# Four layers over one adjacency matrix: the last layer's first group taken ahead of the bank copies, the bias as a column, the centring folded into a matmul, and two edits at the panels

## The chip, the cores and the metric

One core of a Trainium2 chip runs the whole program. The metric is device time in microseconds (us). The kernel before takes 1125.97 us, the median of three runs (1125.43 to 1126.74). What this measurement can tell from no change is about 0.2%, or 2.3 us.

## What is computed

x is 5120 x 64 and adj 5120 x 5120, both float32. Four layers share adj. Each adds its output to x and normalises every row (layernorm without scale).

```
L0: e = x + c * (diag * x @ W);  h = adj @ (adj.T @ e)
    x = LN(x + LN(h) * gamma + beta + x)
L1: deg = adj.sum(0) + 1;  z = (x @ W1) / sqrt(deg)
    x = LN(x + relu((adj.T @ z + z) / sqrt(deg) + b1))
L2: x = LN(x + 1 - 0.1 * x - 0.01 * sum(x * (adj @ x), axis=1))
L3: s = x @ W3; mask = adj != 0; w = 0.5 ** (nonzeros of the row after this column), the last 100 only
    x = LN(x + (w * mask) @ s + b3)
```

## The kernel before

**Two passes over adj.** A pass (s = 0 for L0, s = 1 for L1 and L2) reads adj in 20 panels of 256 columns. For a panel p TensorE does the first half (80 rows of L494: adj.T @ e into the bank `tacc`), VectorE turns the panel in ten groups of 32x32 blocks (`turn_quads`, L1051) and after eight of them copies the sum out (`take`, L1045), ScalarE clears the bank (`clear_tacc`, L798), TensorE turns the sum back (L520), VectorE reads it into `tv` (L1086 or, with L1's and L2's arithmetic, L1195 to L1214), and ScalarE spreads `tv` over the four partition quadrants into `trep` by twelve copies of 32 x 128 (`spread`, L814, the tile xT in a row). The second half (`second_half`, L536 and L549) then adds adj @ (that panel's rows): eight blocks c = 0 to 7, each of 8 wide matmuls (`quad_adds`) and 8 narrow ones (`extra_adds`). The source quadrant of block c is x = c mod 4. The second half of panel p is issued behind the first half of panel p+1, and needs `tacc` cleared after block c = 1. VectorE turns panel p only when TensorE has released the buffer with `quad_used`, at the end of a second half. In the first pass VectorE also makes 0/1 masks of the panel (L1059), which SyncE stores, and ScalarE sums degrees (L825).

**End of a pass.** `last_adds` is the second half of the last panel. The narrow matmuls stand first and signal `bank_done`, ScalarE copies their banks out (`extra_out`), the wide ones follow and signal again, and ScalarE and VectorE copy the main banks (`main_out`). `turn_group(s, 0)`, which turns the first of five groups of eight row blocks, stands after block `turn_at`.

**Groups of L2.** L2's end (product with x, row sum, subtraction, centring, squares, variance, root, scaling) and L3's projection run for five groups i = 0 to 4 (`order(1)`), as a software pipeline: `due(n, T)` says which group has its stage T at step n = 8i + T - LEAD. Steps below zero run ahead of the last layer, the others are spread over its first 40 steps. GpSimd does the subtraction (L454) and the squares (L460); VectorE the rest.

**Last layer.** Four row groups r of 1280 rows, 40 steps n each. A step: TensorE counts nonzeros with two mask matmuls per chunk c (512, 512, 256 columns; L736 `rest`, L738 `upto`), ScalarE turns counts into exponents (L957), VectorE casts them to weights (L1338), and TensorE weighs (`weigh`, L703, the previous step's weights). `weigh` of group i's steps needs `v_ready[2]`, VectorE's low half of the projected group (L1282). When all five groups are turned, GpSimd adds the bias to all of xb in one instruction (L463), and xb goes to `ez` by DMA as the residual. The sums of row group r are copied out (`sums_out`), turned back by TensorE (`turn_out`, L473) and normalised by VectorE in eight pieces spread over steps (`finish`); after the last row group the pieces run in a row, unhidden.

Of the kernel before, what the change touches and what calls it, by code (L numbers as in the profile page):

```python
# [23 lines left out]
P = 128  # L24
# [19 lines left out]
def resnorm_kernel(nc, x, adj, W_u, diag_u, par_u, W_i, diag_i, par_i, gamma, beta, W1, b1, W3, b3, out):  # L44
# [15 lines left out]
    TAKE = 8  # L60
    BACK_AT = 1
# [16 lines left out]
    with ctx:  # L78
# [33 lines left out]
        def weights(n, c):  # L112
# [10 lines left out]
        rows = sb("rows", [P, 4, F])  # L123
        par = sb("par", [P, 4])
# [35 lines left out]
        trep_ready = [sem(f"trep_ready{s}") for s in range(2)]  # L160
# [15 lines left out]
        xb3_ready = sem("xb3_ready")  # L176
# [45 lines left out]
        FSTEPS, FROOT = 8, 5  # L222
# [5 lines left out]
        LEAD = 2 * KB  # L228
        (T_TURN, T_PRODUCT, T_OUTER, T_MEAN, T_CENTER, T_VAR, T_ROOT, T_INVERSE, T_END, T_XT, T_XT_OUT,
         T_XW, T_HIGH, T_LOW) = 0, 1, 2, 3, 4, 6, 7, 8, 10, 11, 12, 13, 14, 15  # L230

        def due(n, d):

            i, off = divmod(n + LEAD - d, KB)
            return [i] if off == 0 and 0 <= i < NB else []
# [45 lines left out]
        def _(sp):  # L281
# [28 lines left out]
            for i, v in ((2, b1), (3, b3)):  # L310
                sp.dma_start(rows[:, i, :], v.rearrange("(a n) -> a n", a=1).broadcast_to([P, F])).then_inc(in_late, 16)
# [37 lines left out]
            sp.wait_ge(xb3_ready, 1)  # L349
# [19 lines left out]
        def _(pool):  # L369
            pool.memset(W2[:, :, :], 0.0).then_inc(made_zero, 1)  # L370
            pool.memset(ident[:, :], 0.0).then_inc(ident_ready, 1)
# [24 lines left out]

            bc, mean = rows[:, 1, :], sm[:, 5, 0:1]
# [3 lines left out]
            pool.wait_ge(beta_mean, 2)  # L401
            for b in range(NB):
# [45 lines left out]

            for n in range(-LEAD, K):
                for i in due(n, T_OUTER):  # L450
                    b, w = order(1)[i], hg[i % 2][:, :, :]
                    pool.wait_ge(outer_ready, i + 1)
                    outer = sm[:, 6, b * KB:(b + 1) * KB].rearrange("p (n a) -> p n a", a=1).broadcast_to([P, KB, F])
                    pool.tensor_tensor(w, xb[:, b * KB:(b + 1) * KB, :], outer, ALU.subtract).then_inc(less_outer, 1)  # L454
                for i in due(n, T_CENTER):
                    w = hg[i % 2][:, :, :]
                    pool.wait_ge(cen_ready, NB + i + 1)
                    if i:
                        pool.wait_ge(var_ready, NVARS0 + i)
                    pool.tensor_tensor(junk[:, :, :], w, w, ALU.mult).then_inc(sq3_ready, 1)  # L460

            pool.wait_ge(xt_done[2], NB)
# [6 lines left out]
        def _(pe):  # L469
# [84 lines left out]
            def operands_are_there(s, p):  # L554
# [5 lines left out]
                pe.wait_ge(trep_ready[s], p + 1)  # L560
# [29 lines left out]
            def last_adds(s, turn_at):  # L590
# [3 lines left out]
                extra_adds(s, par_, range(C), False, True).then_inc(bank_done[s], 1)  # L594
                for c in range(C):
                    last = quad_adds(s, par_, c, False, True)
                    if c == turn_at:
                        turn_group(s, 0)
                last.then_inc(bank_done[s], 1)

            def first_pass():
# [12 lines left out]
                last_adds(0, 3)  # L614
# [12 lines left out]
            def second_pass():  # L627
# [4 lines left out]
                last_adds(1, 1)  # L632
# [73 lines left out]
            def turn_out(r, c, dst):  # L706

                pe.wait_ge(oT_ready[c], r + 1)
                for q in range(FB[c]):
                    last = turned(dst[:, q * P:(q + 1) * P], hT[:, c * BANK + q * P:c * BANK + (q + 1) * P])  # L710
                last.then_inc(o_back, 1)

            def groups_step(n):
# [4 lines left out]
                for i in due(n, T_XT):  # L718
                    if i == 0:
                        pe.wait_ge(hT_ready[1], 3)  # L720
                        pe.wait_ge(hT_ready_v[1], 2)
# [660 lines left out]
```

## Time and profile before

| | us |
|---|---|
| median of 3 runs | 1125.97 |
| the profiled execution, its own time | 1125.32 |
| its span, first to last instruction | 1123.4 |
| TensorE busy | 1059.8 (94%) |
| VectorE busy | 907.8 (81%) |
| ScalarE busy | 649.0 (58%) |
| GpSimd busy | 70.6 (6%) |
| chain that ended last: TensorE's share | 87% |
| chain that ended last: VectorE's share | 7% |

The busy shares are means over stages. The stages by the trace: start to 34 us, first pass to 402, normalisation and projections to 438, second pass to 809, first group of L2 to 827, last layer to 1108, tail. In a row, an idle time in brackets is that of the engine just before the instruction, and the name behind the arrow is who ended it.

### The profile page before, as it was taken

To read this page: it belongs to the slowest core of one execution; us is meant where nothing else is said; L and a number is where in the kernel's file an instruction comes from. 1 tells how busy PE (TensorE), PEld (TensorE's weight loads), DVE (VectorE), ACT (ScalarE), POOL (GpSimd) and SP (SyncE) were. 2 spreads that over 40 slices of the span, in tenths; PEclk is the share of its full clock that TensorE was granted. 3 is DMA by queue.
4 is the path that set the end of the run, shared out by engine and by line. 5 is a ranking of instruction groups with operands and counts; after the bars stand their busy time and mean duration, and the time that the engine had idled before them with its cause. 6 is when DMAs were issued, how large, how long until landed. Compare 5 with 4: busy or idle time off the path is not lost.

```text
span 1123.4 us, 41956 instructions
## 1 busy us (share of the span) xinstructions
PE 1059.8 (94%) x16520; PEld 683.7 (61%) x16520; DVE 907.8 (81%) x1539; ACT 649.0 (58%) x1606; POOL 70.6 (6%) x139
## 2 busy tenths in 40 slices
PE   7789999999999978999999999999679899999995
PEld 6566666666666656556666666666446565655653
DVE  5979999999999974568787887878289768778786
ACT  2676778787878743232323232332257688888784
POOL 3000000000000001010101010110021100000000
PEclk9899999999999989999999999999979999999998
DMA  9999999999999607788898989895830296444301
GB/s 275 350 323 309 356 363 361 360 363 360 366 358 367 220 12 234 254 255 283 280 306 276 311 273 314 274 298 187 162 74 1 63 219 141 95 94 94 70 0 24
DMA packets 267019, 261.87 MB, mean 233 GB/s; under 512 B 26285, under 2 KB 266965, under 8 KB 266965
## 3 DMA queue, kind: packets, MB, share of 16 engines
q1 hardware_dynamic: 266000, 261.00, 76.5%
q8 instruction: 33, 0.54, 0.2%
q10 hardware_dynamic: 964, 0.15, 0.1%
q14 instruction: 22, 0.17, 0.1%
HBM read 232.28 MB, written 27.53 MB: 231 GB/s over the span
## 4 chain that ended last, share of the span: by engine, by line
PE 87%; DVE 7%; ACT 2%; issue 2%; ACTq 0%; POOL 0%; DVEq 0%; POOLq 0%
PE ps L494 29%; PE ps L536 25%; PE ps L703 8%; PE ps L736 7%; PE ps L738 7%; PE ps L549 7%; DVE at L1051 3%; PE ps L487 1%; PE ps L520 1%; PE ps L473 1%; ACT ez L780 1%; DVE wr L1338 1%; DVE hT L1059 1%; PE ps L647 0%; ACT at L957 0%
## 5 line engine op out<-in xcount | busy, mean ns | idle before, releaser
L1051 DVE STREAM_TRANSPOSE at<-nat 128x1024 f32<-128x1024 f32 x380 | 436.7, 1209 | 49.2 <-PE ps L549 49.2
L494 PE MATMUL ps<-nat,ez 128*64 128x256 f32 x3200 | 359.6, 383 | 2.8 <-issue 2.3
L536 PE MATMUL ps<-at,xT 32*64 32x512 f32 x3840 | 336.1, 598 | 2.7 <-issue 2.7
L536 PE MATMUL ps<-at,tv 32*64 32x512 f32 x1280 | 326.1, 598 | 0.0
L494 PEld LDWEIGHTS ps<-nat,ez 128*64 128x64 f32 x3200 | 231.6, 138 | 117.4 <-issue 9.8
L957 ACT ACTIVATE at<-ps 128x512 int16<-128x512 f32 (+1 forms) x480 | 218.2, 529 | 60.7 <-PE ps L738 60.4
L1338 DVE CAST wr<-at 128x512 fp32r<-128x512 bf16 (+1 forms) x480 | 176.7, 400 | 57.4 <-ACT at L957 37.6
L825 ACT ACTIVATE work<-at 128x1280 bf16<-128x1280 f32 x154 | 193.3, 1256 | 0.5
L814 ACT ACTIVATE xT<-tv 32x128 f32<-32x128 f32 x480 | 147.5, 307 | 37.0 <-DVE tv L1214 31.4
L549 PEld LDWEIGHTS ps<-at,xT 32*64 32x64 f32 x3840 | 123.1, 133 | 57.4 <-issue 55.7
L536 PEld LDWEIGHTS ps<-at,xT 32*64 32x64 f32 x3840 | 118.3, 132 | 43.5 <-issue 43.1
L703 PE MATMUL ps<-wr,s 128*128 128x512 f32 (+1 forms) x480 | 133.0, 385 | 3.2 <-DVE wr L1338 3.2
L736 PE MATMUL ps<-nat,rest 128*128 128x512 fp8e4 (+1 forms) x384 | 133.3, 347 | 0.0
L549 PE MATMUL ps<-at,xT 32*64 32x128 f32 x3840 | 126.9, 273 | 6.5 <-issue 6.5
L738 PE MATMUL ps<-nat,upto 128*128 128x512 fp8e4 (+1 forms) x384 | 124.6, 345 | 0.0
L549 PE MATMUL ps<-at,tv 32*64 32x128 f32 x1280 | 116.5, 273 | 6.8 <-ACT ps L798 4.1
L549 PEld LDWEIGHTS ps<-at,tv 32*64 32x64 f32 x1280 | 104.5, 133 | 26.9 <-ACT ps L798 15.7
L798 ACT ACTIVATE ps<-ident 128x256 f32<-128x256 f32 x40 | 15.5, 388 | 174.6 <-DVE tT L1045 174.6
L536 PEld LDWEIGHTS ps<-at,tv 32*64 32x64 f32 x1280 | 96.4, 132 | 29.9 <-issue 29.4
L1059 DVE TENSOR_SCALAR hT<-at 128x2560 fp8e4<-128x2560 f32 x80 | 114.0, 1488 | 0.4
L703 PEld LDWEIGHTS ps<-wr,s 128*128 128x128 f32 x480 | 79.0, 190 | 12.5 <-DVE wr L1338 4.1
L736 PEld LDWEIGHTS ps<-nat,rest 128*128 128x128 bf16 x384 | 37.5, 98 | 49.0 <-issue 19.0
(139 smaller groups left out, 667.4 us busy)
## 6 DMA issues: line engine op xcount, KB each, us to landing
nat<-in_adj SPq DMA_DIRECT2D x390, 512.0 KB, 7.1
mask_t<-hT SPq DMA_DIRECT2D x80, 320.0 KB, 7.1
nat<-mask_t SPq DMA_DIRECT2D x64, 320.0 KB, 6.9
at<-mask_t SPq DMA_DIRECT2D x16, 320.0 KB, 10.0
xa<-in_x SPq DMA_DIRECT2D x5, 256.0 KB, 4.6
ez<-xb SPq DMA_DIRECT2D x16, 80.0 KB, 2.2
out_x<-xa SPq DMA_DIRECT2D x16, 80.0 KB, 2.1
W<-in_L_gnn_W_u ACTq DMA_DIRECT2D x2, 16.0 KB, 3.6
```

The costliest lines, as they stand in the source:

```text
L494: return mm(tacc[h * F:(h + 1) * F, 0:PW], ez[:, k, :], nat[:, k, :], start=opens, stop=(k >= K - 2), skip_group_check=True)
L536: last = mm(hacc[h * F:(h + 1) * F, q * BANK:(q + 1) * BANK], x_of_quadrant(par_, q, x, j), cols[:, h, :, :], start=(first and c == 0), st ...
L549: last = mm(extra[q][h * F:(h + 1) * F, :], x_of_quadrant(par_, q, x, j), cols, start=(first and c == 0), stop=(last_panel and c == C - 1) ...
L703: mm(acc[c], s2[:, K - 1 - n, :], weights(n, c), start=(n == 0), stop=(n == K - 1), skip_group_check=True).then_inc(w_used, 1)
L736: mm(cnt[c], rest[:, :], mask[(n - 1) // KB][:, KB - 1 - (n - 1) % KB, cols], start=False, stop=False, skip_group_check=True)
L738: mm(cnt[c], upto[:, :], mask[n // KB][:, KB - 1 - n % KB, cols], start=(n == 0), stop=False, skip_group_check=True).then_inc(cnt_done, 1)
L814: last = nc.scalar.activation(trep[par_][q * QP:(q + 1) * QP, x, :, :], tv[par_][x * QP:(x + 1) * QP, :, :], copy)
L825: nc.scalar.activation(slot, quad[par_][:, c, :, :], copy, accum_out=degq[:, bass.ds(p, 1), c]).then_inc(deg_done, 1)
L957: nc.scalar.activation(wbits[c][n % 2], cnt[c], ACT.Relu).then_inc(bits_ready, 1)
L1051: V.transpose(quad[par_][:, :, GK * grp:GK * (grp + 1), :].rearrange("p c k a -> p k c a"), nat[:, GK * grp:GK * (grp + 1), :].rearrange(" ...
L1059: V.tensor_scalar(mstage[m].rearrange("p (c k a) -> p c k a", c=2, k=K), quad[par_][:, 2 * m:2 * m + 2, :, :], 0.0, None, ALU.not_equal, s ...
L1338: V.tensor_copy(weights(n, c), wbits[c][n % 2].bitcast(BF16)).then_inc(w_ready, 1)
```

## The change

Five things, all in one diff.

1. **Spread by source quadrant.** The twelve copies go x by x, with a semaphore for each x, and TensorE waits for quadrant x at block c = x. In `last_adds` the narrow and wide matmuls of x = 0 and 1 come before the narrow ones of x = 2 and 3.
2. **Panel 1 of the first pass.** `take` stands after four turned groups, the read of `tv` after seven.
3. **First group of L2 ahead of the bank copies.** Row means of all of xb are taken once after the pass. The group's chain is written out on VectorE (with the subtraction) and ScalarE (with the squares) before `main_out`; `turn_x` of the group stands before `turn_group(1, 1)`, and its projection after the counts of step 0. LEAD goes from 16 to 11 and the stages get new steps. GpSimd does subtraction and scaling of groups 1 to 4, ScalarE their squares.
4. **Bias and centring.** b3 becomes a column added in `sums_out`; L463 is gone. `turn_out` multiplies with `halves` (128 x 64, both halves' centring matrices stacked) instead of turning, so that `finish` has five pieces instead of eight. `finish_last` is written for the tail with squares on ScalarE.
5. **Start.** GpSimd adds beta to xb behind all of `make_e` instead of beside it.

```diff
-    LEAD = 2 * KB
-    (T_TURN, T_PRODUCT, T_OUTER, T_MEAN, T_CENTER, T_VAR, T_ROOT, T_INVERSE, T_END, T_XT, T_XT_OUT,
-     T_XW, T_HIGH, T_LOW) = 0, 1, 2, 3, 4, 6, 7, 8, 10, 11, 12, 13, 14, 15
+    LEAD = 11
+    (T_TURN, T_PRODUCT, T_OUTER, T_CENTER, T_SQUARE, T_VAR, T_ROOT, T_INVERSE, T_XT, T_XT_OUT,
+     T_XW, T_HIGH, T_LOW) = -2, 0, 1, 3, 4, 5, 6, 6, 8, 9, 9, 10, 11
...
 def second_half(s, p, par_, back_of, first=False):
     operands_are_there(s, p)
     for c in range(C):
+        if c < XS:
+            spread_is_there(s, p, c)
...
 def last_adds(s, turn_at):
-    extra_adds(s, par_, range(C), False, True).then_inc(bank_done[s], 1)
-    for c in range(C):
+    for x in range(XS):
+        spread_is_there(s, NP - 1, x)
+        adds = extra_adds(s, par_, (x, x + XS), False, True)
+        if x < XS - 2:
+            quad_adds(s, par_, x, False, True)
+    adds.then_inc(bank_done[s], 1)
+    for c in range(XS - 2, C):
         last = quad_adds(s, par_, c, False, True)
         if c == turn_at:
             turn_group(s, 0)
...
-    last_adds(0, 3)
+    last_adds(0, 4)
...
-    last_adds(1, 1)
+    last_adds(1, 3)
+    turn_x(2, 0, order(1)[0], xb, turn[0])
+    pe.wait_ge(hT_ready[1], 3)
+    pe.wait_ge(hT_ready_v[1], 2)
     turn_group(1, 1)
...
 def turn_out(r, c, dst):
     for q in range(FB[c]):
-        last = turned(dst[:, q * P:(q + 1) * P], hT[:, c * BANK + q * P:c * BANK + (q + 1) * P])
+        last = mm(dst[:, q * F:(q + 1) * F], hT[:, c * BANK + q * P:c * BANK + (q + 1) * P], halves[:, :],
+                  start=True, stop=True)
...
 ScalarE, spread:
-    for q in range(Q):
-        for x in range(XS):
+    for x in range(XS):
+        for q in range(Q):
             if x != q:
                 last = ...
-    last.then_inc(trep_ready[s], 1)
+        last.then_inc(trep_ready[s][x], 1)
...
 VectorE, first_panel:
-    turn_quads(0, p, par_, range(TAKE))
+    turn_quads(0, p, par_, range(TAKE_1 if isinstance(p, int) else TAKE))
     take(0, p)
-    after = NG - 1 if isinstance(p, int) and p == 0 else NG
+    after = NG - 1 if isinstance(p, int) and p == 0 else TAKE_1 + 3 if isinstance(p, int) else NG
...
 ScalarE, end of the second pass:
     extra_out(1)
+    squares_of_w3(0)
+    root(NVARS0, order(1)[0] * KB, KB)
     main_out(1, (2, 0))
+    turned_out(2, 0, turn[0][:, :])
...
 VectorE, end of the second pass:
+    product(0)
+    outer_sum(0)
+    less_mean(0)
+    sum_and_variance(0)
+    inverse_root(NVARS0, order(1)[0] * KB, KB)
+    V.tensor_tensor(group(xb, order(1)[0]), ...).then_inc(x_ready[2], 1)
     main_out(1, (2, 0))
...
 GpSimd:
-    pool.tensor_tensor(xb[:, :, :], xb[:, :, :],
-                       rows[:, 3, :].rearrange("p (a f) -> p a f", a=1).broadcast_to([P, K, F]),
-                       ALU.add).then_inc(xb3_ready, 1)
...
 sums_out:
-    nc.scalar.activation(hT[:, 0:BANK], acc[0], copy).then_inc(oT_ready[0], 1)
+    nc.scalar.activation(hT[:, 0:BANK], acc[0], ACT.Identity, bias=bias3).then_inc(oT_ready[0], 1)
```

What the program's order shows at three places follows; line numbers of the kernel before and of the changed one differ by some.

VectorE in panels 0 and 1 of the first pass, before (STREAM_TRANSPOSE turns groups of `nat`, COPY tT is `take`, TENSOR_REDUCE tv the read, TENSOR_SCALAR hT the masks of a panel):

```order
L1059 TENSOR_SCALAR hT<-at 128x2560 x4
L1095 TENSOR_REDUCE dg<-ident 128x32
L1051 STREAM_TRANSPOSE at<-nat 128x4x8x32 x8
L1045 COPY tT<-ps 128x256
L1051 STREAM_TRANSPOSE at<-nat 128x4x8x32 x2
L1086 TENSOR_REDUCE tv<-ps 128x128
```

and in the changed kernel:

```order
L1087 TENSOR_SCALAR hT<-at 128x2560 x4
L1123 TENSOR_REDUCE dg<-ident 128x32
L1079 STREAM_TRANSPOSE at<-nat 128x4x8x32 x4
L1073 COPY tT<-ps 128x256
L1079 STREAM_TRANSPOSE at<-nat 128x4x8x32 x3
L1114 TENSOR_REDUCE tv<-ps 128x128
L1079 STREAM_TRANSPOSE at<-nat 128x4x8x32 x3
```

The copy moved ahead of four turned groups, the read ahead of three.

TensorE between the last wide matmul of the second pass and the first weighing, before (ident,hT is `turn_group`, ident,xb `turn_x`, W,xT the projection):

```order
L473 MATMUL ps<-ident,hT 128x128 x4
L473 MATMUL ps<-ident,xb 128x128 x4
L487 MATMUL ps<-W,xT 128x128 x4
L738 MATMUL ps<-nat,upto 128x512 x2
L738 MATMUL ps<-nat,upto 128x256
L473 MATMUL ps<-ident,hT 128x128 x4
```

and in the changed kernel:

```order
L477 MATMUL ps<-ident,xb 128x128 x4
L477 MATMUL ps<-ident,hT 128x128 x4
L753 MATMUL ps<-nat,upto 128x512 x2
L753 MATMUL ps<-nat,upto 128x256
L491 MATMUL ps<-W,xT 128x128 x4
L751 MATMUL ps<-nat,rest 128x512
```

The turning of the first group moved ahead of the second turn_group, the projection behind the first counts.

VectorE around the low half of group 1 in row group 0, before (CAST wr are the weights of a step, s<-ps,s the low half, RECIPROCAL starts an inverse root):

```order
L1338 CAST wr<-at 128x512 x2
L1338 CAST wr<-at 128x256
L1282 SCALAR_TENSOR_TENSOR s<-ps,s 128x8x64
L1338 CAST wr<-at 128x512 x2
L1338 CAST wr<-at 128x256
L1000 RECIPROCAL sm<-sm 128x8
```

and in the changed kernel:

```order
L1390 CAST wr<-at 128x512 x2
L1390 CAST wr<-at 128x256
L1390 CAST wr<-at 128x512 x2
L1390 CAST wr<-at 128x256
L1300 TENSOR_TENSOR work<-work,sm 128x512
L1311 SCALAR_TENSOR_TENSOR s<-ps,s 128x8x64
L1390 CAST wr<-at 128x512 x2
```

The low half moved from behind the casts of step 7 to behind those of step 8, and the centring of the next group now stands directly ahead of it.

## Rows read from the trace of the kernel before

**Rows 1.** Windows: busy us and count by engine, clock, DMA share.
```profile
100.00:200.00 100.00, 100.00 (x1993) 65.07 (x1979) 96.10 (x88) 80.94 (x165) 0.00 (x0) 1.00 1.07 355
600.00:700.00 100.00, 100.00 (x2082) 64.40 (x2085) 80.89 (x130) 29.51 (x102) 9.33 (x25) 1.00 0.93 297
```

**Rows 2.** Timeline of three engines, panels 1 and 2 of the first pass.
```profile
48.03 0.19 ACT L825 ACTIVATION_READ_ACCUMULATOR work<-at 128x1 f32 x1
50.28 0.39 ACT L798 ACTIVATE ps<-ident 128x256 f32<-128x256 f32 x1 [2.06 <-DVE tT L1045]
50.72 0.32 PE L549 MATMUL ps<-at,tv 32*64 32x128 f32 x1 [4.15 <-ACT ps L798]
61.49 9.13 DVE L1051 STREAM_TRANSPOSE at<-nat 128x1024 f32<-128x1024 f32 x8 [3.00 <-PE ps L549]
```

**Rows 3.** Windows of 2 us after two of TensorE's waits.
```profile
52.00:54.00 2.00, 2.00 (x32) 1.21 (x24) 2.00 (x3) 1.09 (x4) 0.00 (x0) 0.50 1.11 350
796.00:798.00 2.00, 2.00 (x91) 2.00 (x85) 0.00 (x0) 0.00 (x0) 0.00 (x0) 0.50 1.09 220
```

**Rows 4.** Timeline of TensorE at the end of the first pass.
```profile
396.48 1.16 PE L647 MATMUL ps<-center,hT 128*128 128x128 f32 x8
...
402.08 0.33 PE L622 MATMUL ps<-degq,dg 128*32 128x40 f32 x8
404.11 1.13 PE L647 MATMUL ps<-center,hT 128*128 128x128 f32 x8 [1.71 <-DVE hT L1126]
```

**Rows 5.** Timeline of three engines, second pass into last layer.
```profile
791.48 3.81 ACT L814 ACTIVATE xT<-tv 32x128 f32<-32x128 f32 x12 [1.55 <-DVE tv L1214]
795.43 0.29 PE L549 MATMUL ps<-at,tv 32*64 32x128 f32 x1 [2.66 <-ACT xT L814]
809.11 1.42 DVE L1126 COPY hT<-ps 128x256 f32<-128x256 f32 x4 [17.67 <-PE ps L536]
819.52 0.68 DVE L1277 TENSOR_TENSOR xb<-work,sm 128x512 f32<-128x512 f32 x1
820.35 1.09 PE L473 MATMUL ps<-ident,xb 128*128 128x128 f32 x4 [9.70 <-DVE xb L1277]
827.49 0.82 PE L703 MATMUL ps<-wr,s 128*128 128x512 f32 x3
```

**Rows 6.** Timeline around the bias addition, steps 28 to 31.
```profile
878.90 5.59 POOL L463 TENSOR_TENSOR xb<-xb,rows 128x2560 f32<-128x2560 f32 x1 [10.19 <-PE ps L473]
879.91 6.54 DVE L1338 CAST wr<-at 128x512 fp32r<-128x512 bf16 x6 [0.98 <-ACT at L957]
884.83 1.44 PE L703 MATMUL ps<-wr,s 128*128 128x512 f32 x3 [3.25 <-DVE wr L1338]
887.76 0.41 PE L736 MATMUL ps<-nat,rest 128*128 128x512 fp8e4 x1
...
888.80 0.83 PE L703 MATMUL ps<-wr,s 128*128 128x512 f32 x3
...
890.48 0.82 PE L703 MATMUL ps<-wr,s 128*128 128x512 f32 x3
```

**Rows 7.** Timeline of casts on VectorE, without and beside a GpSimd instruction.
```profile
829.43 1.12 DVE L1338 CAST wr<-at 128x512 fp32r<-128x512 bf16 x3
831.42 1.42 POOL L454 TENSOR_TENSOR work<-xb,sm 128x512 f32<-128x512 f32 x1 [7.55 <-DVE sm L1258]
831.86 1.81 DVE L1338 CAST wr<-at 128x512 fp32r<-128x512 bf16 x3
```

**Rows 8.** Timeline of 128x128 matmuls, and of the tail.
```profile
835.84 1.05 PE L487 MATMUL ps<-W,xT 128*128 128x128 f32 x8
...
1110.38 1.31 PE L473 MATMUL ps<-ident,hT 128*128 128x128 f32 x10 [0.69 <-ACT hT L968]
1111.07 1.62 DVE L1305 TENSOR_REDUCE work<-ps 128x256 f32<-128x512 f32 x3 [0.32 <-PE ps L473]
...
1118.61 0.82 DVE L1328 TENSOR_TENSOR xa<-work,sm 128x640 f32<-128x640 f32 x1
```

More of the change, by code:

```diff
@@ L944, in groups_step @@
                     turned_out(2, i, turn[i % 2][:, :])
[L945 removed]
+                for i in ([0] if n == 0 else due(n, T_HIGH)):
                     act.wait_ge(xw_done[2], i + 1)
@@ L1239, in _, with product @@
             done[0] = before + (NP - 2) * X2_LINKS
+            dve.wait_ge(x2_kept, 2 * NP)
+            link(V.tensor_reduce(sm[:, 0, 0:K], xb[:, :, :], AX_X, ALU.add))
+            link(V.tensor_scalar(sm[:, 0, 0:K], sm[:, 0, 0:K], 1.0 / F, None, ALU.mult))
+            def product(i):
+                b, w = order(1)[i], hg[i % 2][:, :, :]
+                src = turned_group(1, i)
+                if i >= 2:
+                    dve.wait_ge(x_ready[2], i - 1)
+                V.tensor_tensor(by_half(w), src, by_half(group(xa, b)), ALU.mult).then_inc(h_read, 1)
+                dve.wait_ge(h_read, i + 1)
@@ new lines, in outer_sum @@
+            def outer_sum(i):
+                b, w = order(1)[i], hg[i % 2][:, :, :]
+                mean, outer = (sm[:, c, b * KB:(b + 1) * KB] for c in (0, 6))
+                link(V.tensor_reduce(outer, w, AX_X, ALU.add))
+                ins = V.tensor_scalar(outer, outer, R_CONST, None, ALU.mult)
+                if i == 0:
+                    link(ins)
+                    link(V.tensor_tensor(w, group(xb, b), over_f(outer, KB), ALU.subtract))
+                else:
+                    ins.then_inc(outer_ready, 1)
+                    dve.wait_ge(outer_ready, i)
+                link(V.tensor_tensor(mean, mean, outer, ALU.subtract))
@@ L1286, in _, with finish @@
+                for i in ([0] if n == 0 else due(n, T_LOW)):
+                    low_half(i)
             for n in range(-LEAD, 0):
                 groups_step(n)
-            def finish(r, c, i, whole=False):
-                n = RB if whole else FB[c]
-                at_ = 0 if whole else SLOT[c]
-                blk = bass.ds(r * RB + F0[c], n)
-                o = work[:, at_:at_ + n, :] if whole else hg[0][:, at_:at_ + n, :]
-                sq = work[:, RB:2 * RB, :] if whole else hg[1][:, at_:at_ + n, :]
-                mean, ss = sm[:, 0, at_:at_ + n], sm[:, 1, at_:at_ + n]
+            def finish(r, c, i):
+                n, at_, blk = FB[c], SLOT[c], bass.ds(r * RB + F0[c], FB[c])
+                o, sq = hg[0][:, at_:at_ + n, :], hg[1][:, at_:at_ + n, :]
@@ L1298, in finish @@
                 if i == 0:
-                    if not whole and c == 2:
+                    if c == 2:
                         dve.wait_ge(y_ready, r * NC + 1)
-                    for cc_ in (range(NC) if whole else (c,)):
-                        src = (turn[0], turn[1], cnt[0] if whole else turn[0])[cc_]
-                        dst = o[:, F0[cc_]:F0[cc_] + FB[cc_], :] if whole else o
-                        dve.wait_ge(o_back, r * NC + (cc_ + 1 if whole else (1, 2, 3)[cc_]))
-                        ins = V.tensor_reduce(dst, src[:, 0:CW[cc_]].rearrange("p (q h f) -> p q f h", h=2, f=F), AX_X, ALU.add)
-                        if not whole:
-                            ins.then_inc(o_read, 1)
```

190 lines of the change are left out of this document (99 added, 91 removed).

## The prediction

> **What bounds the kernel now.** I read the page's 40 slices first, then the waits, then timelines wherever TensorE stands still. The windows [rows 1] show two steady stages. In the first pass TensorE is busy 100 of 100 us and VectorE 96, with the DMA engines full; in the second TensorE is busy all the time and VectorE 81. Nothing in the change makes these panels shorter. A panel there is a loop (turned groups, take, clearing, rest of the second half, release of the buffer), and the copies of the spread are long done when TensorE comes to them. So the time lies in the places between. Five have an idle TensorE or a late partner: panels 1 and 2 of the first pass [rows 2], the end of the first pass [rows 4], the end of the second [rows 5], the bias addition [rows 6] and the tail [rows 8]. The last layer is TensorE's: a step takes 890.48 - 888.80 = 1.68 us [rows 6], of which the casts need 1.12 [rows 7].
>
> **Early emptying of panel 1's bank.** TensorE waits 4.15 us for ScalarE's clearing [rows 2], which waits for the take behind eight turned groups. Behind four, the take comes 4 x 1.14 = 4.6 us earlier (eight take 9.13), at some 45.7. ScalarE is then in the degree sums of panel 0 and free at 48.22, so the clearing starts at 48.25 instead of 50.28: TensorE gains 2.0 us. Behind the wait stands a stretch at half clock, 0.50 in the window from 52 to 54 [rows 3]. If the shorter wait spares it, TensorE gains some 2 more. VectorE, which waited 3.00 us for TensorE's release and began panel 2 at 61.49 [rows 2], was itself free at 58.49. Its own order costs it 0.6, since it now waits for the bank's turning inside panel 1. It starts panel 2 at 59.1, a gain of 2.4. Panel 2's take then no longer waits for TensorE's late first half, worth about 1 more, and from then on the loop has its old length. Term: -3.5; bounds -2.4 and -5.5 (if TensorE's whole 4.15 and the half clock go, less what VectorE needs).
>
> **End of the first pass.** The spread's quadrants bring nothing: TensorE comes to `last_adds` when the copies are done. turn_group(0, 0) stood behind extras and four wide blocks, and stands now behind five. Between 396.48 and 402.08 [rows 4] lie the turn_group with its second half (2.0 us) and four wide blocks, so a block is 0.9. ScalarE's squares and VectorE's root follow from it, VectorE's bank copies stand behind these, and TensorE already waits 1.71 us for them at 404.11 [rows 4]. It all comes 0.9 later. Term: +0.9; bounds 0 and +1.0.
>
> **Second pass into the last layer, the main term.** TensorE waits 2.66 us for the last of twelve copies, to 795.43; they run from 791.48 for 3.81 [rows 5]. By quadrant the first three are done at 792.45, before TensorE asks at 792.77. The others come each 0.95 later, while a block with its narrow ones keeps it 1.4. So the wait goes, and with it the half clock from 796 [rows 3]. From 792.8, four wide blocks at 0.9, eight narrow at about 0.25 and the turn_group at 0.66 end at 799.0. Then comes the group's chain. Before, it ran from the end of the bank copies (809.11 + 1.42 = 810.5) to 819.52 + 0.68 = 820.2, 9.7 us [rows 5]. From that go three instructions of the second group (1.6), the mean's reduction and scaling (0.9), and, for two GpSimd operations with hand-overs replaced by one on VectorE and one on ScalarE, 0.9; one small one comes in (0.2). That leaves 6.5 to 6.8, so the scaled group is there at 805.8. ScalarE's bank copies lie beside it. VectorE's 1.42 come now behind it, to 807.2, and hold up turn_group(1, 1), while turn_x uses the time. TensorE has stood for 2 to 3.5 us, and I take half clock for what follows: turn_group to 808.2, counts of step 0 to 809.4, projection 2.0, ScalarE's high half 0.65. VectorE has in its queue, ahead of the low half, product and sum of group 1, the casts, and the centring of group 1, which waits for GpSimd. Low half at 813.5, first weighing at 813.6 against 827.49 [rows 5]: 13.9 earlier. At full clock it would be 15.4; with another us of waiting for GpSimd and a late bank copy 12. Term: -13.9.
>
> **Bias addition.** GpSimd's L463 takes 5.59 us and six casts beside it 6.54 in place of 2.24. TensorE waits 3.25 and then runs its weighing in 1.44 instead of 0.83 [rows 6]. Without it the next counts would begin 4.9 us before 887.76: 881.3 (884.83 less 3.25, and the wait's hand-over) + 0.6 of weighing + 1.0 of projection. The column costs nothing: `sums_out` has as many instructions of as many elements. Term: -4.9; bounds -3.3 (the wait alone) and -5.1.
>
> **Rest of row group 0.** Here the order speaks against the change. The low half of group i is now behind the casts of step 8i, and for i = 1 to 3 behind the centring of the next group (third order piece). TensorE asks for it in the very next weighing. Casts end some 0.3 us ahead of that, so it waits 0.68 + 0.68 + 0.1 - 0.3 = 1.15 three times and 0.5 once: 3.9. In return the short waits for the scaled group (0.32, three times) go, since GpSimd has a step for it. Term: +2.9; bounds +1 and +8, the upper if GpSimd's eight instructions also stop TensorE. Beside such an instruction of 1.42 us three casts took 1.81 instead of 1.12 [rows 7], 0.7 more, which the 0.56 us free in a step nearly covers. The Trainium skill (SBUF — State Buffer, Who interferes with whom) states the harder rule: whoever issues first holds the shared pair for its whole instruction and the other fully blocks. By it each cast step would lose up to the whole 1.42. Rows 6 agree with it better than rows 7.
>
> **turn_out.** Ten transposes cost 1.31 us, 0.13 each, and a 128x128 matmul of W 1.05 / 4 = 0.26 [rows 8]. The new one has the same weights with 64 columns: between 0.13 and 0.26, I take 0.18, since its stream is half but its weight load whole. On TensorE's path in three row groups: 3 x 10 x 0.05. Term: +1.5; bounds 0 and +3.9. The five pieces of `finish` for eight change nothing, as VectorE's work there lies beside TensorE's.
>
> **Tail.** VectorE's reads start at 1111.07 and its last product ends at 1118.61 + 0.82 = 1119.43 [rows 8]. Gone are the mean's reduction and scaling, the centring, the squares on VectorE and one pass of reading, four of 0.82 and one of 0.2. Two squares of ScalarE hide behind the other chunks; the third (0.3 with hand-over) doesn't, nor 0.7 for slower matmuls. The fused reads take as long as the old. 1119.43 becomes 1115.6. Term: -3.8; bounds -2.5 and -4.2.
>
> **GpSimd's beta addition** moves out of make_e's way, but TensorE's first half there ends when it did, so I take nothing, at most -0.6.
>
> **Sum.** -3.5 + 0.9 - 13.9 - 4.9 + 2.9 + 1.5 - 3.8 = -20.8. The profiled execution took 1125.32 (span 1123.4), 0.65 below the median: 1104.5, and within 0.7 of that for a median.
>
> **Rivals.**
> - *More goes than I count* (clock stays full into step 0, 1.5; panels gain 5.5; VectorE catches up so that row group 0 loses 1 only): 1104.5 - 1.5 - 2 - 1.9 = 1099. For it: in every place I took the dearer clock. Against: TensorE does stand before turn_x, as it did before.
> - *VectorE and GpSimd bind row group 0*: eight instructions of GpSimd in the casts' way at 0.7 to 1.4 each, 5.6 to 11 instead of being covered: 1104.5 + 5.6 = 1110, up to 1115. By the Trainium skill's rule on the shared pair (SBUF — State Buffer, Who interferes with whom), taken at its word, it would be the upper one. For it: rows 6. Against: before, as many stood there, and rows 7 is what one did.
> - *The masks bind*: their loads begin at 792.8 whatever the change does. If the first came only where the old counts began, the main term would be the lost waits of the tail end alone, some 3 us: 1115. Against: the old trace shows no wait for a mask at 824, and only the first of five has to be there at 808.
> - *Slower*: the split semaphores stretch the loop of every panel, since TensorE now asks four times in a second half. 38 steady panels at 0.62 us each would eat 23 us and give 1127 or more; 0.55 is where it breaks even. Against: the copies are done several us before, and a satisfied wait beside 0.9 us of matmuls has cover.
>
> **How the numbers follow.** Forecast 0.58, more 0.16, row group bound 0.14, masks 0.04, slower 0.03, anything else 0.05. The likeliest gives 1104.5. 1098.5 to 1111 takes in the first two and the lower half of the third. About 0.2% (2.3 us) is what a measurement can tell. All cases but the slower and part of the last are faster by more than that: faster 0.94, same 0.02, slower 0.04.
>
> **What would show it.** Right if the new profile has panel 2's first turned group at 59, the last turn of the second pass before 800 with full clock from 793, turn_x near 806, the first weighing near 813.6 less the 2.6 gained before, no wait at steps 28 to 31, TensorE waits of about 1 us for the low half at steps 9, 17 and 25, and matmuls of turn_out at 0.18. The chain there is what makes or breaks the forecast: if it takes 10 us and not 6.8, the result is 1108; if casts of 1.8 us come with TensorE waits in most steps, it is the second rival.

## The result and the profile after

The changed kernel takes 1110.56 us (median of 4 runs, 1109.25 to 1111.25) against 1126.36 (4 runs, 1125.43 to 1127.95): a ratio of 0.9866, interval 0.9849 to 0.9882. Run again with other kernels it took 1109.93 (5 runs), 0.9846 (0.9824 to 0.9869). The forecast was 1104.5: it took 20.8 us off, and 15.8 came off. The profiled execution took 1111.18 us, with a span of 1109.5 against 1123.4.

The start of the page of the changed kernel: the span, then busy time, share and instructions of each engine.

```profile
span 1109.5 us, 42005 instructions
PE 1060.6 (96%) x16560; PEld 685.2 (62%) x16560; DVE 884.8 (80%) x1494; ACT 653.1 (59%) x1614; POOL 60.4 (5%) x138
```

**First pass.** Timelines of VectorE, ScalarE and TensorE of the changed kernel, the counterparts of [rows 2, 4]: start, duration, engine, line, operation, and in brackets the idle time before it with what ended it.

```profile
59.05 1.24 DVE L1079 STREAM_TRANSPOSE at<-nat 128x1024 f32<-128x1024 f32 x1
381.05 0.39 ACT L812 ACTIVATE ps<-ident 128x256 f32<-128x256 f32 x1 [1.03 <-DVE tT L1073]
403.90 2.04 PE L664 MATMUL ps<-center,hT 128*128 128x128 f32 x8 [2.56 <-DVE hT L1154]
```

Panel 2 starts 2.4 us earlier, as forecast (59.1), and the last clearing comes 1.6 earlier (381.05 for 382.67). But TensorE comes out of its wait for the bank copies at nearly the old time (403.90 for 404.11): it waits 2.56 us there instead of 1.71, and the eight matmuls behind it take 2.04 instead of 1.13 [rows 4]. A second profile of the same program (experiment 10) starts panel 2 only here:

```profile
60.88 2.37 DVE L1079 STREAM_TRANSPOSE at<-nat 128x1024 f32<-128x1024 f32 x2 [1.49 <-ACT work L839]
```

**Second pass into the last layer.** ScalarE's last spread, then TensorE and VectorE, in place of [rows 5].

```profile
789.76 3.85 ACT L828 ACTIVATE xT<-tv 32x128 f32<-32x128 f32 x12 [1.55 <-DVE tv L1242]
796.31 0.66 PE L477 MATMUL ps<-ident,hT 128*128 128x128 f32 x4
...
803.80 1.12 PE L477 MATMUL ps<-ident,xb 128*128 128x128 f32 x4 [3.22 <-DVE xb L1320]
805.17 1.09 PE L477 MATMUL ps<-ident,hT 128*128 128x128 f32 x4 [0.26 <-issue]
811.11 0.85 PE L720 MATMUL ps<-wr,s 128*128 128x512 f32 x3 [0.51 <-DVE s L1311]
```

```profile
797.07 0.69 DVE L1279 TENSOR_TENSOR work<-ps,xa 128x512 f32<-128x512 f32 x1 [3.00 <-PE ps L477]
803.05 0.69 DVE L1320 TENSOR_TENSOR xb<-work,sm 128x512 f32<-128x512 f32 x1
```

The wait of 2.66 us for the last copy is gone. The group's chain runs from 797.07 to 803.05 + 0.69 = 803.74, 6.7 us where 6.5 to 6.8 were counted. From the start of the last spread to the first weighing 811.11 - 789.76 = 21.35 us pass, before 827.49 - 791.48 = 36.01 [rows 5].

**Row group 0.** TensorE around the first projection and the next low half.

```profile
818.28 0.82 PE L720 MATMUL ps<-wr,s 128*128 128x512 f32 x3
...
820.37 0.83 PE L720 MATMUL ps<-wr,s 128*128 128x512 f32 x3
821.91 1.16 PE L491 MATMUL ps<-W,xT 128*128 128x128 f32 x8 [0.71 <-ACT xT L808]
...
823.90 0.82 PE L720 MATMUL ps<-wr,s 128*128 128x512 f32 x3
...
825.58 0.83 PE L720 MATMUL ps<-wr,s 128*128 128x512 f32 x3
...
828.28 0.84 PE L720 MATMUL ps<-wr,s 128*128 128x512 f32 x3 [0.77 <-DVE s L1311]
```

And what ends those two waits, on ScalarE and VectorE:

```profile
821.24 0.62 ACT L808 ACTIVATE xT<-ps 128x512 f32<-128x512 f32 x1
826.94 0.69 DVE L1300 TENSOR_TENSOR work<-work,sm 128x512 f32<-128x512 f32 x1
827.54 0.68 DVE L1311 SCALAR_TENSOR_TENSOR s<-ps,s 128x512 fp32r<-128x512 f32 x1
```

Read the distance from weighing to weighing. It is 1.68 us in a bare step. With the projection it is 823.90 - 820.37 = 3.53, where the old kernel had 2.56. With the low half behind the centring it is 828.28 - 825.58 = 2.70. The first repeats four times, the second three times. Between first and last weighing lie 811.11 to 1096.68, 285.57 us; before it was 280.36, and there the bias addition was still inside.

**turn_out and the tail.** TensorE's group of the halves' matmuls from 876 us on (busy us, mean ns), and the tail's ten with their weight loads, for [rows 8].

```profile
L727 PE MATMUL ps<-halves,hT 128*128 128x64 f32 x80 | 10.1, 275 | 0.8 <-ACT hT L994 0.8
```

```profile
1099.31 2.31 PEld L727 LDWEIGHTS ps<-halves,hT 128*128 128x128 f32 x20 [1.01 <-ACT hT L994]
1099.31 2.44 PE L727 MATMUL ps<-halves,hT 128*128 128x64 f32 x20 [0.78 <-ACT hT L994]
...
1102.00 1.19 DVE L1378 TENSOR_REDUCE sm<-work 128x4 f32<-128x256 f32 x3
```

Ten matmuls take 2.44 us, 0.24 each, and each counts two records of matmul and two of weight load, where a transpose counts one of each. From the last weighing to the end of the span it is 1109.5 - 1096.68 = 12.8 us, before 15.55.

### The profile page after: what moved, and what is told of

It is laid out like the page before. It is cut to its first block, busy times and chain, and to the rows that moved or that the text cites. A ratio compares the mean times of both kernels' runs of the same rounds, so it can differ in the third digit from the quotient of the medians.

```text
span 1109.5 us, 42005 instructions
## 1 busy us (share of the span) xinstructions
PE 1060.6 (96%) x16560; PEld 685.2 (62%) x16560; DVE 884.8 (80%) x1494; ACT 653.1 (59%) x1614; POOL 60.4 (5%) x138
## 4 chain that ended last, share of the span: by engine, by line
PE 90%; ACT 4%; DVE 3%; issue 2%; ACTq 0%; POOL 0%; DVEq 0%; POOLq 0%
PE ps L498 31%; PE ps L540 25%; PE ps L720 8%; PE ps L751 7%; PE ps L753 7%; PE ps L553 7%; PE ps L491 1%; ACT at L983 1%; PE ps L524 1%; ACT work L839 1%; PE ps L477 1%; PE ps L727 1%; PE ps L664 1%; PE ps L689 0%; ACT ez L794 0%
## 5 line engine op out<-in xcount | busy, mean ns | idle before, releaser
L1390 DVE CAST wr<-at 128x512 fp32r<-128x512 bf16 (+1 forms) x480 | 171.0, 387 | 82.3 <-ACT at L983 60.5
L553 PEld LDWEIGHTS ps<-at,xT 32*64 32x64 f32 x3840 | 122.4, 131 | 58.8 <-issue 55.9
L540 PEld LDWEIGHTS ps<-at,xT 32*64 32x64 f32 x3840 | 117.6, 131 | 40.3 <-issue 40.0
```

Source lines behind the costliest of these rows:

```text
L540: last = mm(hacc[h * F:(h + 1) * F, q * BANK:(q + 1) * BANK], x_of_quadrant(par_, q, x, j), cols[:, h, :, :], start=(first and c == 0), st ...
L553: last = mm(extra[q][h * F:(h + 1) * F, :], x_of_quadrant(par_, q, x, j), cols, start=(first and c == 0), stop=(last_panel and c == C - 1) ...
L1390: V.tensor_copy(weights(n, c), wbits[c][n % 2].bitcast(BF16)).then_inc(w_ready, 1)
```

## The experiments

"First to last weighing" is always the distance of these two on TensorE. A profile is one execution; medians are of 5 or 6 runs (12 in experiment 11), each ratio is to the kernel before on the same chip, and its interval is 0.13 to 0.24% to either side. So the times settle differences of some 3 to 4 us between experiments, and smaller ones are read from the traces.

**1. A step apart.**

```
-        LEAD = 11
+        LEAD = 12
-         T_XW, T_HIGH, T_LOW) = -2, 0, 1, 3, 4, 5, 6, 6, 8, 9, 9, 10, 11
+         T_XW, T_HIGH, T_LOW) = -2, 0, 1, 3, 4, 5, 6, 6, 8, 9, 10, 11, 12
```

> All against 1110.6 us, the median of the changed kernel. Here projection, high half and low half of the last layer's groups 1 to 4 stand one step behind the copy of the turned group (9, 10, 11 become 10, 11, 12, and the lead 12 for 11), so that everything ahead of them comes one step earlier. Theory (two stages of the last layer's chain that share a step cost TensorE a wait each): the projection loses its 0.97 us in each of four groups, and the low half, whose step no longer has the centring in it, 0.68 in each of three, 5.9 in all: 1104.7. Rival (the longer weigh-to-weigh distance at the projection is what GpSimd or the clock costs there, not the order): nothing gained, 1110.6 or, with one step more of GpSimd's work ahead of the first counts, 1111 to 1112.

Measured: 1105.94 us (1102.79 to 1106.79), ratio 0.981 (0.9786 to 0.9834). First to last weighing 279.87, 5.7 less. TensorE, the same stretch:

```profile
821.68 0.83 PE L720 MATMUL ps<-wr,s 128*128 128x512 f32 x3
822.35 1.05 PE L491 MATMUL ps<-W,xT 128*128 128x128 f32 x8
...
824.24 0.83 PE L720 MATMUL ps<-wr,s 128*128 128x512 f32 x3
```

The projection has no wait, and its distance is 824.24 - 821.68 = 2.56, the old value: 0.97 less in four groups. The low half's distance falls from 2.70 to 2.09 in three. Together that is the 5.7. The first weighing comes 0.65 later behind its turn_group (6.59 for 5.94); in this order the next group's centring stands ahead of the casts, and VectorE waits 1.02 us for GpSimd's subtraction before it.

**2. The low half first.** In VectorE's `groups_step` the loop over T_LOW moves ahead of the one over T_CENTER.

> Only the order within a step is changed: VectorE's low half of group i ahead of the centring of group i+1. Theory (TensorE's waits of about 1 us for the low half at steps 9, 17 and 25 are the centring's 0.68 us that stands ahead of it, with what the copy of the high half leaves): 3 x 0.68 and 0.4 or so ahead of the first weighing, 2.0 to 2.5: 1108.3. Rival (the low half waits for ScalarE's high half, and the centring only fills that time): nothing, 1110.6.

Measured: 1107.81 us (1106.37 to 1108.76), ratio 0.9833 (0.9811 to 0.9856). First to last weighing 283.85, 1.7 less, and the first weighing 0.6 sooner behind its turn_group: 2.3. The distance of 2.70 becomes 2.10:

```profile
824.59 0.83 PE L720 MATMUL ps<-wr,s 128*128 128x512 f32 x3
826.68 0.85 PE L720 MATMUL ps<-wr,s 128*128 128x512 f32 x3 [0.17 <-DVE s L1311]
```

So the centring's place costs 0.60 of the 1.02 us. The other 0.42 stays, here and in experiment 1, where the low half has no centring in its step either; only 0.17 of it is a named wait, for the low half itself.

**3. Transposes.** The kernel leaves out the adding of the two halves and the last centring, so its output is not the program's; it is there for its time alone.

```
-                    last = mm(dst[:, q * F:(q + 1) * F], hT[...], halves[:, :], start=True, stop=True)
+                    last = turned(dst[:, q * P:(q + 1) * P], hT[...])
```

> The sums of the last layer are turned out by transposes again, as before the change; the adding of the two halves and the last centring are left out, and the reads take the first columns of the bank, so that VectorE's work is that of the changed kernel. Theory (a matmul with the halves has a weight load and a stream twice, 20 records of each for 10 matmuls in the tail, and takes 0.24 us, a transpose once and 0.13): 30 x 0.12 = 3.6 in the row groups and 1.1 in the tail: 1105.9. Rival (the size that I forecast, 0.18 each; the rest of the distance at the row groups' borders comes from something else): 1.5 and 0.5: 1108.6.

Measured: 1105.06 us (1103.55 to 1106.51), ratio 0.9813 (0.979 to 0.9836). First to last weighing 282.18, 3.4 less; the tail 11.7, 1.1 less. The group of TensorE's transposes, and the tail's weight loads:

```profile
L477 PE MATMUL ps<-ident,hT 128*128 128x128 f32 x40 | 5.8, 279 | 0.8 <-ACT hT L993 0.8
1093.78 1.08 PEld L477 LDWEIGHTS ps<-ident,hT 128*128 128x128 f32 x10 [1.01 <-ACT hT L993]
```

Forty transposes have forty records and 5.8 us; forty matmuls with the halves had eighty and 10.1. A load is 2.31 / 20 = 0.116 us there and 0.108 here, and W's matmuls, with 128 columns and also two records each, take 0.26 [rows 8] where these with 64 take 0.24. So half the columns save 0.02, and the time goes by the number of records. Loads and matmul records double together, so no run here tells which of the two binds. The Trainium skill (TensorE: Matmul & The Clock Gate, LDWEIGHTS) says that a load goes by the columns of the weights; those are 128 in both, and the trace agrees with 0.116 and 0.108.

**4. The old end of the first pass.** `last_adds(0, ...)` with all narrow blocks first and the turning behind the fourth wide block (`turn_at` 3).

> The end of the first pass alone in its old order: all narrow blocks first, then the wide ones with the turning behind the fourth. Theory (the place of the turning and the mixing of narrow and wide blocks each cost what they show, 0.9 and some 0.5, because squares, root and bank copies follow from the turning and TensorE waits 2.56 us for them): the degree sums come 0.5 earlier, the wait for the bank copies falls, and 1.4 us are gained: 1109.2. Second way: the shorter wait also moves or spares the stretch at half clock behind it (404 to 406), up to 1 more: 1108.2. Rival (this end is bound by the masks' transfers, for which ScalarE waits 3.44 us at 394): nothing, 1110.6.

Measured: 1109.44 us (1106.42 to 1110.34), ratio 0.9845 (0.982 to 0.9869), not apart from the changed kernel's. In its profile TensorE waits 1.70 us for the bank copies and not 2.56. The narrow blocks' order shows nothing: from the last clearing to the degree sums it is 19.1 to 20.1 us in the five profiles with the old end and 19.4 to 20.0 in the nine with the new one. From the last clearing of the first pass to the first of the second it is 56.2 us here; in the same five the mean is 55.9 (55.6 to 56.4), in the nine 56.9 (56.1 to 57.7). So the new end costs some 0.9, as forecast, though the ranges overlap.

**5. The spread whole.** ScalarE's two loops in the old order, one wait for the last copy.

> The spread in its old order, all of quadrant after quadrant, and TensorE waits once, for the last of its twelve copies; the rest as in the changed kernel. Theory (the split took away the wait of 2.66 us at the end of the second pass and the half clock behind it): TensorE waits some 2.6 us again at about 791, the first weighing comes 2.6 later, and with a stretch at half clock behind it up to 4.5; in the panels of the second pass nothing: 1113.2 to 1115. Rival (the time ahead of the first weighing is set by ScalarE's and VectorE's copies behind, not by TensorE): 1110.6.

Measured: 1116.18 us (1114.86 to 1118.33), ratio 0.9906 (0.9886 to 0.9927), against 0.9866: 4.5 us more. TensorE's waits there:

```profile
790.77 0.29 PE L553 MATMUL ps<-at,tv 32*64 32x128 f32 x1 [2.66 <-ACT xT L829]
800.32 1.12 PE L540 MATMUL ps<-at,xT 32*64 32x512 f32 x3 [2.44 <-issue]
807.21 0.63 PE L477 MATMUL ps<-ident,hT 128*128 128x128 f32 x4 [1.04 <-DVE hT L1155]
```

The old wait is back to the hundredth. A second stop of 2.44 us stands in the middle of the wide blocks, ended by nothing but TensorE's own issue, and TensorE comes out of it at half clock (window; the granted clock, third from the end, is 0.54, with 0.50 as the half):

```profile
800.00:802.00 2.00, 1.68 (x16) 0.61 (x24) 1.12 (x3) 0.75 (x2) 0.00 (x0) 0.54 1.12 214
```

Last spread to first weighing is 25.88 us against 21.35. The split is worth more than its wait. The second stop is no accident of this run: the kernel before has it too, 1.21 us at 805.33 in its first profile, 1.51 in experiment 7, and in experiment 11

```profile
804.90 1.12 PE L536 MATMUL ps<-at,xT 32*64 32x512 f32 x3 [2.56 <-issue]
```

So all four profiles with the whole spread have a stop 13.5 to 14.2 us behind the start of the last spread, and none of the ten with the split spread has one there. What ends it stays open.

**6. Eight groups ahead of the take.** `TAKE_1 = 8`, and panels 0 and 1 as before.

> Panels 0 and 1 of the first pass in their old order: eight turned groups ahead of the take. Theory (the early emptying brings the first pass 1.5 to 2.5 us, as panel 2 and the last clearing show, and the end of the pass gives part of it back by its wait for the bank copies and its half clock): panel 2's first turned group 2.4 later, the last clearing 1.6 later, the median between 1111.5 and 1113. Rival (nothing of it is left behind the end of the first pass): 1110.6 within 0.5. My forecast's own term would give 1114.1.

Measured: 1110.57 us (1108.89 to 1114.98), ratio 0.9862 (0.9838 to 0.9886). The time agrees with the rival, and 3.5 us, the forecast's term, would lie outside the interval. The trace has more to say. Panel 2 starts at 60.52, the last clearing at 381.73. But runs also differ in when VectorE turns its first group (18.15 to 19.21 us), so both are better counted from there. Panel 2 then starts 42.3 to 43.1 us later in the five profiles with the old take, 40.0 to 40.3 in seven of the nine with the early one, and 41.5 and 41.8 in the other two, where a stretch at half clock lies at 55.5 to 59.5. The last clearing comes 363.5 to 364.6 later with the old take (mean 363.8) and 361.2 to 363.8 with the early one (mean 362.3). So about 1.5 us are left at the end of the first pass, less than the times can show.

**7. The bias column alone**, put into the kernel before.

```
+            sp.dma_start(bias3[0:F, :], b3.rearrange("(n a) -> n a", a=1)).then_inc(in_late, 16)
-            pool.tensor_tensor(xb[:, :, :], xb[:, :, :],
-                               rows[:, 3, :].rearrange("p (a f) -> p a f", a=1).broadcast_to([P, K, F]),
-                               ALU.add).then_inc(xb3_ready, 1)
-                nc.scalar.activation(hT[:, 0:BANK], acc[0], copy).then_inc(oT_ready[0], 1)
+                nc.scalar.activation(hT[:, 0:BANK], acc[0], ACT.Identity, bias=bias3).then_inc(oT_ready[0], 1)
```

> The kernel before with one part of the change alone: the last bias as a column, added where the sums are copied, and GpSimd's addition over all of xb gone. Theory (two steps of row group 0 go back to the others' length): 4.9 us less than the kernel before, a ratio of 0.9956. Rival (only TensorE's named wait of 3.25 us goes): 0.9971. Second rival (a bias operand makes ScalarE's or VectorE's copies of the sums longer, three row groups and the tail): 0.9971 to 0.998.

Measured: 1119.55 us (1118.89 to 1123.13), ratio 0.9934 (0.9914 to 0.9954), if anything more than 4.9 us. The trace has the size: first to last weighing 275.60 against 280.36, 4.8 less. The second rival is out in size; the copy with the bias does take 0.69 us in the tail instead of 0.60.

**8. Centring in the weights**, on top of experiment 1. Row groups 0 to 2 are turned out by transposes, VectorE adds the halves, and the last layer's weights and bias are centred once, early in the second pass:

```
+            link(V.tensor_reduce(sm[:, 6, 0:1], W2[:, 3, :], AX_X, ALU.add))
+            link(V.tensor_scalar(sm[:, 6, 0:1], sm[:, 6, 0:1], -1.0 / F, None, ALU.mult))
+            for h in range(2):
+                hp = slice(h * F, (h + 1) * F)
+                link(V.tensor_scalar(W2[hp, 3, hp], W2[hp, 3, hp], sm[hp, 6, 0:1], None, ALU.add))
...
+                    V.tensor_reduce(o, turn[c % 2][:, 0:n * P].rearrange("p (q h f) -> p q f h", h=2, f=F), AX_X,
+                                    ALU.add).then_inc(o_read, 1)
```

> Built on the kernel in which projection, high half and low half have a step of their own (1105.9 us, first weighing to last 279.9). In the three row groups the sums are turned out by transposes again and VectorE adds the two halves in an instruction of its own; the centring is done once on the last layer's weights and bias, by six small instructions of VectorE at the start of the second pass. The last row group keeps the matmuls with the halves. Theory (a transpose costs TensorE 0.13 and the matmul with the halves 0.24, and VectorE's work beside the row groups is hidden): first weighing to last 276.5, 3.4 less, nothing else changes: 1102.5. Rival (VectorE, with the longer reads, three more instructions for each row group, makes casts late): half of it or nothing, 1104 to 1106.

Measured: 1102.18 us (1099.6 to 1105.51), ratio 0.9777 (0.9754 to 0.98), and 276.41 first to last weighing. It beats both kernels: 24 us less than the kernel before, and about 8 less than the changed one.

**9. The same with the old first pass** (experiments 4 and 6 in it).

> The kernel with centred weights (1102.2 us) with the first pass as before the change: eight turned groups ahead of the take in panels 0 and 1, and the old end of the pass with the turning behind the fourth wide block. Theory (the early emptying is worth nothing by the last clearing, and the new end costs 0.7 to 1.2 us between the last clearing and the second pass): 1101.2, between 1100.5 and 1102.2. Rival (the early emptying is worth the 2 us that panel 2 shows): 1103 to 1104.

Measured: 1102.02 us (1100.34 to 1103.0), ratio 0.9784 (0.9763 to 0.9805): no difference to experiment 8. Both edits to the first pass together are worth nothing that the times can show; from the traces one would expect 1.5 - 0.9 = 0.6 us for them.

**10. The changed kernel again.**

> The changed kernel once more, for a second profile. In the eight profiles of kernels with the same passes the start of the last spread of the second pass lies between 786.8 and 790.4, and the stretches at half clock near 32, 50, 76, 404, 440 and 460 us come and go. Theory (where those stretches fall is not decided by the change): this profile has the last spread anywhere in that range and not again at 789.76, first to last weighing again at 285.6, tail 12.8. Rival (the passes repeat): 789.8 within 0.3. The median again at 1110.6 within 1.

Measured: 1109.93 us (1107.45 to 1111.49). Last spread 790.58, first to last weighing 285.55, tail 12.8. The last layer repeats to 0.02 us, the passes don't: panel 2 of the first pass starts 1.8 us later than in the first profile.

**11. The kernel before again.**

> The kernel before once more, for a second profile. The two profiles with its passes have the last spread at 791.48 and 791.25. Theory (the passes of the changed kernel are 1 to 2 us shorter by the split spread and the narrow blocks' order, and the rest is chance of the clock): 791.4 within 1. Rival (all 2.7 us between the means is chance): 788 to 790. First to last weighing again at 280.4, tail 15.5.

Measured: 1125.76 us (12 runs, 1124.38 to 1128.84), ratio to itself 0.999 (0.9977 to 1.0004). Last spread 791.28, first to last weighing 280.55, tail 15.6. But last spread to first weighing is 37.57 us, where the first profile has 36.01 and experiment 7 has 38.70: the second stop (2.56 us for 1.21) and the clock differ.

**12. The copy a step earlier.** T_XT_OUT 9 becomes 8, all else as changed.

> In the changed kernel only ScalarE's copy of the turned group is moved one step ahead, into the step of the turning itself, so that the projection one step later finds it done. Theory (TensorE's wait at the projection is for that copy, which stood in the projection's own step): the distance at steps 5, 13, 21 and 29 falls from 3.53 to 2.56, 3.9 us less, and at most 0.6 of it comes back at each group, because the relu behind the copy now waits for the turning: 1106.7 to 1109. Rival (the copy in the turning's step only moves the wait to the counts behind it): 1110.6.

Measured: 1106.06 us (1103.55 to 1109.08), ratio 0.9826 (0.9803 to 0.9848). The four distances of 3.53 are 2.55 or 2.56, and nothing comes back in the steps behind them. One distance at the first border of row groups is 2.30 instead of 1.35, so first to last weighing falls by 3.05 and not by 3.9. That distance is 1.32 to 1.37 in the thirteen other profiles, and its cause is not known.

## Why the forecast was too low by 6 us

Profile against profile, each piece between two marks of the trace (here the miss is 6.9 us; between the medians it is 6):

| piece | forecast | measured | marks |
|---|---|---|---|
| both passes | -2.6 | -1.7 | last spread at 789.76 for 791.48 |
| second pass into last layer | -13.9 | -14.7 | spread to first weighing, 21.35 for 36.01 |
| bias addition | -4.9 | -4.9 | two steps of 5.18 + 3.97 are 1.68 + 2.56 in experiment 7 |
| rest of row group 0 | +2.9 | +6.7 | first to last weighing +5.2, less the other two |
| turn_out | +1.5 | +3.4 | experiment 3 |
| tail | -3.8 | -2.7 | last weighing to end, 12.8 for 15.55 |
| sum | -20.8 | -13.9 | span 1109.5 for 1123.4 |

The second pair of profiles (experiments 10 and 11) has -0.7 for the passes, -16.7 for the second row, +5.0 from first to last weighing and -2.8 for the tail, -15.2 in all. So the first two rows hold to 1 or 2 us, the others to 0.2.

**Rest of row group 0: the step that failed.** The term was +2.9, and +6.7 came. The forecast read the order at the low half and found its wait: 1.15 three times and 0.5; 1.02 three times and 0.4 came. It did not look at the next pair, so the wait at the projection stood in the sum at nothing. ScalarE's copy of the turned group and TensorE's projection, which reads it, had numbers 12 and 13 and have 9 and 9. ScalarE comes to the copy (821.24) only behind the activations that turn the step's counts into exponents (1.36 us, from 820.00), so TensorE stands at the projection, 0.97 us a group, 3.9 in all. Experiments 1 and 12 take this away in two ways. The forecast also gave 0.96 back for short waits at the turning; there 1.4 came back. The remaining 0.7 is partly one turning more inside the row group (0.4).

**turn_out: mechanism right, size wrong.** I took 0.18 us between two rows, arguing that half the columns halve the stream. Half the columns save almost nothing (experiment 3), and such a matmul takes 0.24 us: 3.4 came, near the term's upper bound of 3.9. The tail has ten of them as well, 1.1 us more where 0.7 was taken.

**Early emptying: its place right, its worth not.** Panel 2 starts when forecast in the first profile, but the half clock was not spared (48.5 to 52), nor in the second profile (56 to 59.5), where panel 2 starts only 0.6 us sooner than before. By the last clearing about 1.5 us are left on the mean of nine profiles against five (experiment 6), instead of 3.5. I had taken a local gain, and 1 us more for panel 2's take, through 18 panels to the end.

**End of the first pass.** +0.9 was forecast, and 0.9 lies between the means of experiment 4, in the wait that the forecast named.

**GpSimd's beta addition.** Nothing was taken, and nothing shows: the first clearing comes 12.87 us behind VectorE's first turned group before and 12.82 after.

**Second pass into the last layer.** Right in its chain (803.74, forecast 805.8 less the 1.7 gained before) and in the turn_x and half clock behind it; 0.8 better than forecast at the first weighing in this pair of profiles. The half clock was overpriced: the forecast gave it 1.5 us, but TensorE waits for VectorE's low half ahead of the first weighing, and with the clock full throughout (experiment 3's profile) last spread to first weighing is 20.89 us for 21.35, with a wait of 2.34 us there. The split also spared the second stop, which stood in the old trace at 805.33 and which the forecast did not name.

**Tail: the sum did not come out.** Four instructions of 0.82 and one of 0.2 are 3.5 us; less the 0.3 and 0.7 that the forecast gives back, that is -2.5 and not -3.8. -2.7 came, so the terms were nearly right and the addition was off by 1.3. With it the whole sum is -19.5. Among the terms, the slower matmuls were 0.4 dearer, and the sums of squares, which the forecast did not touch, take 1.19 us in three instructions for 0.82 in one.

**The rivals.** "VectorE and GpSimd bind row group 0" gives nearly the measured time, but for another reason. A bare step still takes 1.68 to 1.70, and here is GpSimd beside three casts:

```profile
807.99 1.04 POOL L467 TENSOR_TENSOR work<-xb,sm 128x512 f32<-128x512 f32 x1 [17.00 <-DVE sm L1287]
808.15 1.70 DVE L1390 CAST wr<-at 128x512 fp32r<-128x512 bf16 x3
```

The casts lose 1.70 - 1.12 = 0.58 us beside an overlap of 0.88. The Trainium skill's rule on the shared pair (SBUF — State Buffer, Who interferes with whom), which it states for VectorE's two-port modes, would have them lose all of the overlap; this row is milder, and no row shows in which mode the casts ran. The masks showed no wait. The rival of the split semaphores is out: from the 6th to the 20th clearing of the first pass it is 252.47 us in the profile before and in the one after, and from the 5th to the 20th of the second 270.57. "More goes than I count" is out too: the half clock came behind turn_x, and row group 0 lost more and not less.

**What stays open.** The passes are shorter in every profile of a changed kernel: the last spread starts at 791.48, 791.25 and 791.28 with the old passes, and between 785.26 and 790.58 with the new ones, in eleven profiles. Experiments with the whole spread (786.81), the old take (787.69) and the old end and take (787.66) have it too, so it is none of these alone. The steady panels take the same time in all. What differs lies in the first panels of each pass, and most of it is where TensorE ran at half clock. Windows of the kernel before, then of the changed one (engines' busy us, the granted clock, DMA share):

```profile
460.00:464.00 4.00, 4.00 (x86) 3.07 (x85) 0.00 (x0) 1.86 (x7) 0.24 (x1) 0.64 0.06 20
```

```profile
460.00:464.00 4.00, 4.00 (x96) 3.09 (x97) 1.07 (x1) 1.92 (x7) 0.28 (x1) 1.00 0.04 12
```

Both began this pass at the same time (first clearing at 438.54 and 438.57), and with clock 0.64 the old kernel's panel 2 starts 1.3 us later (464.19 for 462.93). Experiment 1 has such a stretch at the same place, and the second profile of the kernel before has not. Over all fourteen profiles, the first to the fifth clearing of the second pass takes 71.5 to 72.1 us without a stretch at half clock there (five profiles), 73.3 to 73.9 with the one near 440 (six) and 75.2 to 75.5 with the one near 460 as well (three): some 1.7 us for each. The three profiles of old passes have one or two, the eleven others none, one or two. The Trainium skill (TensorE: Matmul & The Clock Gate, What's actually happening) says that the chip's look at TensorE's activity runs freely and doesn't begin anew with a kernel, which fits stretches that come and go in the same program. Whether the change makes them rarer, or whether it is chance, is not shown.

## What to carry over

In a pipeline written as a table of steps, check every pair of producer and consumer on two engines, not only the one that moved most: two stages with the same number cost a wait at each pass unless the producer stands early in its queue. Price a small FP32 matmul by its records in the profile, not by its columns, and move linear work such as centring into the weights where it can be. Measure a gain found early in a long, full pipeline again at the last panel, in more than one profile. And add up a term's parts once more: an arithmetic slip in the tail was worth 1.3 us.

## What the hardware showed

- Ten FP32 transposes of 128x128 show 10 loads and 1.31 us; ten FP32 matmuls with 128x128 weights and 64 columns show 20 loads and 2.44. Four with 128 columns, 8 records, take 1.05.
- Eleven profiles of programs with nearly the same passes have the last spread between 785.3 and 790.6, with half-clock stretches near 34, 50, 78, 404, 440 and 460 us that are there or not; a stretch near 440 or 460 goes with 1.7 us. Two profiles of one program differ there by 0.8. First to last weighing repeats to 0.02 us in the changed kernel and to 0.2 in the one before.
- A stop of 1.21 to 2.56 us without any named wait stands in a straight run of matmuls in all four profiles in which TensorE waited 2.66 us for the spread before; in the ten in which it did not wait, there is none at that place.
